# Ten warm-up matmuls for twelve, two first heads on ScalarE for one, and new position tables in a planned attention and mixture-of-experts kernel

## The chip, the cores and the metric

One Trainium2 chip, all 8 cores: each core takes one sequence of the batch (512 tokens of 128 features) with its own copy of the weights, and no core waits for another. The metric is the device time of the slowest core in microseconds; the profile is taken on that core. A change of about 2% (2.25 us here) is the bound of what is called faster or slower.

## The reference

```
x = layernorm(x)                          # no weights
a = layernorm(x) * ln_w + ln_b            # 512 x 128
q, k, v = a @ wq, a @ wk, a @ wv          # 16 heads of 8
w = softmax(causal(q k^T / sqrt(8)))
x1 = x0 + ((w v) @ wo + x)                # x0 is the input
xn2 = layernorm(x1)
gate = xn2 @ W_gate ; keep the two largest of 8, softmax over them
y = mean over experts of mask * (relu(xn2 @ W1 + b1) @ W2 + b2)
out = x1 + y
```

Everything is float32. All eight experts are computed for all tokens (128 to 512 to 128 features) and weighted by the mask.

## The kernel before, in words

Each engine runs a plan, a list of steps. The functions tensor_plan, scalar_plan, vector_plan and pool_plan give each step a due position and sort by it; a table for each engine (TENSOR_MOVED, SCALAR_MOVED, VECTOR_MOVED, POOL_MOVED, lines 148 to 747) replaces the position of single steps. The engines work through their own list in order and meet only at semaphores, so a step that waits holds everything behind it on its engine. The plan is fixed before the launch.

The steps that matter here, with the lines that issue them:

- WARM n (L1627): n matmuls of the identity with itself, which compute nothing that is used. Each shows as two records. Plan: 12 at the very start, then 2, 2, 3 and 4 between the first real steps.
- YT 0 (PE L1637): two transposes of the normalized input. ScalarE (L1280) and VectorE (L1409) apply ln_w and ln_b to one half each. KP 0 (PE L1649, L1651) makes the first keys and waits for the weights wqkv, which a DMA on ScalarE's queue brings (L1268, behind three smaller ones); QP 0 (L1655) makes the queries.
- KS g (PE L1670, L1673) spreads the keys of four heads, group g, to rows of 32; QS does the same for queries. The keys of group 0 and 1 of the first half of the tokens are written straight to the operand kz, one head at a time: head h goes to ScalarE if h < KZ_SCALAR[g] (step KZ, L1303) and otherwise to VectorE (step KS, L1437). The other groups are copied by ScalarE (L1313) and then spread by DMAs that SyncE issues (L1170, four for each group).
- MX (PE L1689, VectorE L1475): a first pass of scores, from which VectorE takes each row's maximum; NMT (L1699, L1701) puts the negated maximum into the query operand; Q2 (ScalarE L1324) copies it. ST (PE L1715) are the scores again, EX (ScalarE L1332) their exponentials, PM (GpSimd L1239) the causal mask on the diagonal blocks, PV (PE L1732) the product with the values. There are 8 stages (4 groups of heads for each half of the tokens); two PSUM banks hold ST, so ST n waits for EX n-2.
- W n: the expert weights come in 16 pieces through four buffers w_raw. W n on ScalarE (L1344) or VectorE (L1483) rounds piece n to w_hi, W n on GpSimd (L1245) makes the rest w_lo; SyncE loads piece n+4 (L1178, L1180) after that, and between these loads it issues the DMAs of kz.
- XR (GpSimd L1224, L1227, L1231) makes the residual of one half of the tokens.
- L1 n, HID n, HL n, L2 n: 56 chunks of the expert layers, three matmuls for each L1 (L1783 to L1785) and L2 (L1801 to L1804); HID (ScalarE L1373, L1377 or VectorE L1564, L1568) is the relu, HL (GpSimd or VectorE L1132) the low part. CB n (VectorE L1593) weights a sum by the mask, which goes by DMA to DRAM and back (MKT, then L1143 and L1150).
- X1 1, XN2 1 (VectorE L1508 to L1519, with a power of GpSimd L1249), X2T 1 (PE L1616 from xr): the second layernorm of the second half of the tokens, on which the rest of the expert layers hangs.
- OT, OA, OB: the result; the last matmuls are L1816.

Of the kernel before, what the change touches and what calls it, by code (L numbers as in the profile page):

```python
# [131 lines left out]
def mx_slots():  # L132
# [44 lines left out]
    ('ST', 1, 0, 0): 4.0094,  # L177
    ('VP', 0): 4.2856,
    ('KS', 0, 256, 256): 4.5618,
    ('ST', 1, 1, 0): 6.0486,  # L180
    ('QS', 0, 256, 256): 6.3243,
    ('MX', 2, 2, 0): 6.3703,
    ('MX', 3, 0, 0): 6.4162,
    ('ST', 1, 2, 0): 6.5081,
# [42 lines left out]
    ('ST', 4, 0, 1): 15.9493,
    ('KS', 3, 256, 256): 15.9839,
    ('MX', 5, 2, 1): 16.0185,
    ('ST', 4, 1, 0): 16.0876,  # L230
    ('QS', 3, 256, 256): 16.1566,
    ('MX', 5, 3, 0): 17.5757,
    ('MX', 5, 3, 1): 18.2844,
# [41 lines left out]
    ('MX', 7, 2, 1): 25.148,
    ('ST', 6, 1, 0): 25.3184,
    ('MX', 7, 3, 0): 25.4888,
    ('NT', 4): 25.5046,
# [1 line left out]
    ('ST', 6, 1, 1): 25.5125,  # L280
    ('ST', 6, 2, 0): 26.5581,
    ('PV', 5, 0): 26.656,
    ('PV', 5, 1): 26.7529,
# [65 lines left out]
    ('L1', 21): 45.8625,
    ('L1', 22): 45.8655,  # L350
    ('L2', 13): 45.8716,
    ('L1', 23): 46.4934,
# [5 lines left out]
    ('L2', 17): 47.4682,
    ('MKT', 1): 47.6124,
    ('L2', 18): 47.7565,  # L360
    ('L1', 26): 47.8989,
# [1 line left out]
    ('L1', 28): 48.1345,
    ('L2', 19): 48.2275,
    ('L2', 20): 50.1839,
    ('L1', 29): 51.396,
    ('L1', 30): 51.4087,
    ('L1', 31): 52.3505,
    ('L2', 21): 52.4612,
    ('L1', 32): 52.572,  # L370
    ('L1', 33): 53.1898,
    ('L2', 22): 53.8076,
    ('L1', 34): 57.766,
# [1479 lines left out]
```

## Time and profile before

| | us |
|---|---|
| median of 3 runs (112.27 to 119.39) | 112.49 |
| the profiled execution, slowest core | 112.44 |
| its span, first to last instruction, core 0 | 110.7 |
| around the span | 1.74 |
| spans of the other cores | 109.0 to 110.6 |
| PE busy in the span | 105.3 (95%) |
| VectorE, GpSimd, ScalarE busy | 91.8, 89.9, 78.0 |

Busy PE counts a matmul from its start to its modelled end, and the ends overlap; a matmul of 256 columns shows 0.28 us and the next one starts 0.12 us later. So PE's share says little, and the starts of consecutive rows say more. Times below are from the start of each core's own span.

### The profile page before, as it was taken

What the parts mean: (1) busy time and instruction counts of PE and PEld (TensorE: products, weight loads), DVE (VectorE), ACT (ScalarE), POOL (GpSimd) and SP (SyncE); (2) the same over time, 40 slices, a digit from 0 to 9 for tenths busy, and PEclk for the clock granted to TensorE, in tenths of its full rate; (3) what the DMA queues carried; (4) which work ended last, traced back from release to release, by engine and by line L of the source; (5) the groups of instructions that cost most, each with busy time, mean ns of one, the idle gap of its engine ahead of it and who ended that gap; (6) DMA issues with size and microseconds to landing.
All of it is one profiled execution on the core that took longest, in us unless ns stands there. A gap on an engine that the chain in (4) does not pass through costs nothing.

```text
span 110.7 us, 2787 instructions; the slowest of 8 cores (109.0 to 110.7 us)
## 1 busy us (share of the span) xinstructions
PE 105.3 (95%) x852; PEld 92.2 (83%) x852; DVE 91.8 (83%) x302; ACT 78.0 (70%) x187; POOL 89.9 (81%) x117
## 2 busy tenths in 40 slices
PE   4999999999999999999999997999999999999991
PEld 4998788888978786768977997999999988988890
DVE  5857959898989998795899698899998967788881
ACT  0516588898799984899786695886988789948100
POOL 6595968999946499977797977599999989969940
DMA  3695021011546340671230147100026000000003
GB/s 64 123 243 147 0 56 36 12 36 36 131 141 162 84 89 4 181 145 55 95 90 14 34 121 294 30 0 3 6 87 289 8 0 0 0 6 0 0 0 95
DMA packets 9053, 8.07 MB, mean 73 GB/s; under 512 B 1304, under 2 KB 7504, under 8 KB 9040
## 3 DMA queue, kind: packets, MB, share of 16 engines
q1 hardware_dynamic: 8320, 7.58, 24.6%
q10 hardware_dynamic: 720, 0.33, 1.4%
q8 instruction: 7, 0.11, 0.5%
q14 instruction: 6, 0.05, 0.2%
HBM read 6.84 MB, written 0.28 MB: 64 GB/s over the span
## 4 chain that ended last, share of the span: by engine, by line
PE 70%; DMA 12%; POOL 7%; SPq 3%; issue 2%; DVE 2%; ACT 2%; DVEq 0%; POOLq 0%
PE st_ps L1627 7%; PE st_ps L1715 6%; DMA junk<-masks 6%; PE pv_ps L1732 5%; PE shared L1783 5%; DMA w_raw<-in_w_dram 5%; PE shared L1689 5%; PE shared L1785 4%; PE shared L1784 4%; PE pv_ps L1804 3%; PE st_ps L1804 3%; PE pv_ps L1802 3%; PE pv_ps L1801 3%; PE st_ps L1801 3%; PE st_ps L1802 3%
## 5 line engine op out<-in xcount | busy, mean ns | idle before, releaser
L1475 DVE CUSTOM_DVE_ANT_0 junk<-shared,mask 128x384 f32<-128x384 f32 (+2 forms) x64 | 28.2, 486 | 3.7 <-PE shared L1689 2.5
L1332 ACT ACTIVATE p<-st_ps 128x384 f32<-128x384 f32 (+1 forms) x48 | 24.1, 528 | 5.0 <-PE st_ps L1715 4.6
L1245 POOL TENSOR_TENSOR w_lo<-w_raw,w_hi 128x512 fp32r<-128x512 f32 x16 | 21.0, 1319 | 2.3 <-ACT w_hi L1344 1.5
L1239 POOL TENSOR_SCALAR_AFFINE_SELECT p<-p 128x256 f32<-128x256 f32 x32 | 13.3, 433 | 6.5 <-ACT p L1332 6.5
L1689 PE MATMUL shared<-kz,q 128*128 128x512 f32 (+3 forms) x49 | 18.1, 402 | 0.1
L1715 PE MATMUL st_ps<-q,kz 128*128 128x256 f32 x96 | 18.1, 281 | 0.0
L1715 PEld LDWEIGHTS st_ps<-q,kz 128*128 128x128 f32 x96 | 15.4, 189 | 2.7 <-ACT p L1332 1.1
L1132 POOL TENSOR_TENSOR kz<-p,kz 128x256 fp32r<-128x256 f32 (+1 forms) x15 | 14.1, 961 | 1.0 <-ACT p L1377 1.0
L1783 PE MATMUL shared<-x,w_lo 128*128 128x256 f32 (+1 forms) x44 | 13.7, 312 | 0.0
L1132 POOL TENSOR_TENSOR kz<-early,kz 128x256 fp32r<-128x256 f32 x15 | 12.1, 819 | 1.4 <-DVE early L1568 1.2
L1784 PE MATMUL shared<-x,w_hi 128*128 128x256 f32 (+1 forms) x44 | 13.0, 295 | 0.0
L1785 PE MATMUL shared<-x,w_hi 128*128 128x256 f32 (+1 forms) x44 | 13.0, 295 | 0.0
L1132 POOL TENSOR_TENSOR kq<-p,q 128x256 fp32r<-128x256 f32 (+1 forms) x12 | 11.5, 972 | 0.6 <-ACT p L1377 0.6
L1732 PE MATMUL pv_ps<-p,v_op 128*32 128x256 f32 (+1 forms) x192 | 10.7, 349 | 0.3 <-POOL p L1239 0.3
L1373 ACT ACTIVATE kz<-shared,b_t 128x256 fp32r<-128x256 f32 (+1 forms) x17 | 8.5, 502 | 3.1 <-PE shared L1785 1.9
L1627 PE MATMUL st_ps<-ident 128*128 128x128 f32 x46 | 8.6, 354 | 1.6 <-POOL ident L1197 1.6
L1689 PEld LDWEIGHTS shared<-kz,q 128*128 128x128 f32 x49 | 8.7, 188 | 1.7 <-DVE qn L1475 0.9
L1627 PEld LDWEIGHTS st_ps<-ident 128*128 128x128 f32 x46 | 8.1, 267 | 1.6 <-POOL ident L1197 1.6
L1377 ACT ACTIVATE p<-shared,b_t 128x256 f32<-128x256 f32 (+1 forms) x17 | 9.0, 529 | 0.0
L1783 PEld LDWEIGHTS shared<-x,w_lo 128*128 128x128 f32 x44 | 8.3, 188 | 0.8 <-DVE early L1568 0.2
L1564 DVE TENSOR_SCALAR kz<-shared,b_t 128x256 fp32r<-128x256 f32 (+1 forms) x15 | 7.4, 495 | 1.5 <-PE shared L1785 1.4
L1784 PEld LDWEIGHTS shared<-x,w_hi 128*128 128x128 f32 x44 | 8.3, 190 | 0.3
(160 smaller groups left out, 301.2 us busy)
## 6 DMA issues: line engine op xcount, KB each, us to landing
w_raw<-in_w_dram SPq DMA_DIRECT2D x16, 256.0 KB, 4.2
p<-masks SPq DMA_DIRECT2D x2, 768.0 KB, 7.5
kz<-x SPq DMA_DIRECT2D x24, 32.0 KB, 1.9
junk<-masks SPq DMA_DIRECT2D x2, 256.0 KB, 6.0
wqkv_s<-in_wqkv_dram ACTq DMA_DIRECT2D x1, 192.0 KB, 4.2
early<-in_x_dram SPq DMA_DIRECT2D x1, 128.0 KB, 4.2
out_dram<-xr SPq DMA_DIRECT2D x1, 128.0 KB, 1.9
early<-in_x_dram ACTq DMA_DIRECT2D x1, 64.0 KB, 3.0
```

The source lines that it names most:

```text
L1132: engine.tensor_tensor(h_lo[n % RING][:, 0:tokens], hr[n % RING][:, 0:tokens], h_hi[n % RING][:, 0:tokens].bitcast(F32), ALU.subtract).the ...
L1239: g.affine_select(out=v, in_=v, compare_op=ALU.is_ge, fill=0.0, base=0, pattern=[[0, 2], [1, P]], channel_multiplier=-1).then_inc(p_masked, 1)
L1245: g.tensor_tensor(w_lo[:, n, part], w_raw[:, step[1] % WRAW, :], w_hi[:, n, part].bitcast(F32), ALU.subtract).then_inc(w_lo_ready, 1)
L1332: a.activation(p[:, s % 2, h, 4 * u:4 * u + w // P, :].rearrange("p b q -> p (b q)"), st_ps[:, n % 2, 0:w], ACT.Exp, scale=scale).then_inc ...
L1475: last = v.tensor_tensor_reduce(out=junk[:, n % 2, part], in0=bank_of(step)[:, part], in1=mask[:, S - w:S], op0=ALU.add, op1=ALU.min, scal ...
L1627: t.matmul(st_ps[:, 1, 0:P], ident[:, :], ident[:, :], start=True, stop=True)
L1689: last = t.matmul(bank_of(step)[:, at:at + len(heads) * w].rearrange("p (h k) -> p h k", k=w), q1[:, g, i * P:(i + 1) * P], kz[:, g, heads ...
L1715: last = t.matmul(st_ps[:, n % 2, at:at + tiles * P], kz[:, g, h, j * P:(j + 1) * P], q2[:, s % 2, first:first + tiles * P], start=True, s ...
L1732: last = t.matmul(pv_ps[R * h:R * h + R, s % 2, first:first + tiles * P], v_op[:, j, HG * g + h, :], p[:, s % 2, h, 4 * u + at // P:4 * u ...
L1783: t.matmul(bank, w1_of(w_lo, e, c), x2_hi[:, cols], start=True, stop=False)
L1784: t.matmul(bank, w1_of(w_hi, e, c), x2_lo[:, cols], start=False, stop=False)
L1785: t.matmul(bank, w1_of(w_hi, e, c), x2_hi[:, cols], start=False, stop=True).then_inc(l1_filled, 1)
```

## The change

Three edits. The first WARM step has 10 matmuls in place of 12. KZ_SCALAR is [2, 4] in place of [1, 4]: head 1 of group 0 goes to ScalarE, which does KZ 0 1 behind QS 0, and VectorE does two heads in place of three. The tables get new positions, which reorder steps on all four engines. Computation, buffers and DMAs stay the same, and so do the lists of steps apart from the new KZ 0 1. The PSUM banks that VP 0, KS 0, QS 0, KS 1, NT 0, NMT 6, AT 0 and a few more take turn with the new order.

```
-KZ_SCALAR = [1, 4]
+KZ_SCALAR = [2, 4]
...
-WARM = 12
+WARM = 10
...
 TENSOR_MOVED
-    ('ST', 0, 3, 0): 1.7975,
     ('MX', 2, 0, 0): 1.7989,
     ('KP', 1): 2.0521,
     ('NMT', 1): 3.822,
+    ('ST', 0, 3, 0): 3.8342,
...
+    ('KS', 1, 256, 256): 4.182,
+    ('QS', 0, 256, 256): 4.2165,
...
-    ('KS', 1, 256, 256): 8.1542,
...
+    ('QS', 1, 256, 256): 12.1404,
...
-    ('QS', 1, 256, 256): 13.8411,
...
-    ('ST', 3, 3, 0): 14.3783,
     ('PV', 2, 0): 14.5296,
     ('PV', 2, 1): 14.5296,
     ('MX', 5, 0, 0): 14.5928,
     ('MX', 5, 0, 1): 15.5941,
+    ('ST', 3, 3, 0): 15.5948,
...
     ('PV', 4, 0): 22.4499,
     ('PV', 4, 1): 22.4658,
+    ('PV', 4, 2): 22.4738,
+    ('PV', 4, 3): 22.4778,
...
-    ('PV', 4, 2): 23.3075,
-    ('PV', 4, 3): 23.3306,
...
 SCALAR_MOVED
-    ('QS', 0, 0, 256): -0.954,
+    ('QS', 0, 0, 256): -0.9556,
+    ('KZ', 0, 1): -0.9507,
...
+    ('KS', 1, 256, 256): 7.0379,
...
-    ('KS', 1, 256, 256): 10.2776,
...
+    ('W', 4): 14.5779,
...
-    ('W', 4): 15.8935,
...
 VECTOR_MOVED
-    ('W', 0): 5.6534,
...
+    ('W', 0): 7.0984,
...
     ('X1', 1, 3): 45.4609,
-    ('HL', 13): 46.1612,
     ('CB', 0): 46.8614,
+    ('HL', 13): 46.9594,
     ('XN2', 1): 47.0574,
...
 POOL_MOVED
-    ('W', 0): 7.4933,
     ('PM', 1, 1): 7.5095,
...
     ('PM', 1, 3): 8.25,
...
+    ('W', 0): 9.3959,
...
-    ('W', 4): 17.2111,
-    ('PM', 4, 0): 17.4802,
-    ('PM', 4, 1): 19.3034,
-    ('PM', 4, 2): 19.4086,
+    ('W', 4): 18.4297,
     ('XR', 1): 19.5138,
+    ('W', 5): 19.5269,
+    ('PM', 4, 0): 19.5401,
+    ('PM', 4, 1): 19.5664,
+    ('PM', 4, 2): 19.619,
     ('PM', 4, 3): 19.7242,
-    ('W', 5): 19.7242,
...
 def scalar_plan():
     plan = [("CONST",), ("YT", 0), ("KP", 0), ("QP", 0), ("KZ", 0, 0), ("QS",) + SPREADS[0]]
-    plan += [("KZ", 0, h) for h in range(1, KZ_SCALAR[0])] + spreads(2)[:1] + spreads(1) + [("Q2", 0)]
-    rules = [(-1.0 + 0.01 * n, step) for n, step in enumerate(plan)]
+    plan += spreads(2)[:1] + spreads(1) + [("Q2", 0)]
+    rules = [(-1.0 + 0.01 * n, step) for n, step in enumerate(plan)] + [(-0.96, ("KZ", 0, h)) for h in range(1, KZ_SCALAR[0])]
```

In the expert layers after X2T 1, L1 and L2 steps change places by one to four positions, and GT 1 comes four chunks earlier; on ScalarE HID 6 goes ahead of MKT 0, on VectorE GE 0 goes ahead of HID 3.

## Rows read from the trace of the kernel before

**Rows 1.** Part 4 of the page, shares of the chain that ended last.
```profile
PE 70%; DMA 12%; POOL 7%; SPq 3%; issue 2%; DVE 2%; ACT 2%; DVEq 0%; POOLq 0%
```
**Rows 2.** Spans and granted clock of two of the cores.
```profile
core 0: 110.7 us, clock 1.000
...
core 3: 110.6 us, clock 1.000
```
**Rows 3.** Timeline of PE on core 0, first 8 us: start, us, what, idle before.
```profile
1.58 5.49 PE L1627 MATMUL st_ps<-ident 128*128 128x128 f32 x24 [1.58 <-POOL ident L1197]
6.86 0.42 PE L1637 MATMUL pv_ps<-ident,early 128*128 128x128 f32 x1
...
7.29 0.61 PE L1627 MATMUL st_ps<-ident 128*128 128x128 f32 x4
7.99 0.46 PE L1649 MATMUL pv_ps<-early,wqkv_s 128*128 128x128 f32 x2
```
**Rows 4.** Timeline of PE: three rows of core 3, then two of core 6.
```profile
1.58 4.45 PE L1627 MATMUL st_ps<-ident 128*128 128x128 f32 x24 [1.58 <-POOL ident L1197]
...
8.91 0.49 PE L1649 MATMUL pv_ps<-early,wqkv_s 128*128 128x128 f32 x2 [2.21 <-DMA wqkv_s<-in_wqkv_dram]
...
107.56 0.61 PE L1816 MATMUL shared<-ident,o_sb 128*128 128x128 f32 x4
...
7.16 0.46 PE L1649 MATMUL pv_ps<-early,wqkv_s 128*128 128x128 f32 x2
...
105.81 0.61 PE L1816 MATMUL shared<-ident,o_sb 128*128 128x128 f32 x4
```
**Rows 5.** Timeline of VectorE and ScalarE on core 0, 5 to 13 us.
```profile
5.51 0.60 DVE L1429 TENSOR_SCALAR early<-early,mv,rs 128x128 f32<-128x128 f32 x2
...
10.09 1.52 DVE L1437 TENSOR_SCALAR kz<-shared,ones_rows 32x256 fp32r<-32x256 f32 x3
11.82 0.29 DVE L1475 CUSTOM_DVE_ANT_0 junk<-shared,mask 128x128 f32<-128x128 f32 x1 [0.21 <-PE shared L1689]
...
12.22 0.47 ACT L1313 ACTIVATE x<-shared,ones_rows 128x256 fp32r<-128x256 f32 x1 [1.30 <-PE shared L1673]
12.59 1.93 ACT L1303 ACTIVATE kz<-shared,ones_rows 32x256 fp32r<-32x256 f32 x4
```
**Rows 6.** Timeline of PE on core 0, score and value steps and one L1.
```profile
17.11 0.77 PE L1715 MATMUL st_ps<-q,kz 128*128 128x256 f32 x4
...
26.81 0.57 PE L1715 MATMUL st_ps<-q,kz 128*128 128x256 f32 x4
...
41.85 1.07 PE L1732 MATMUL pv_ps<-p,v_op 128*32 128x256 f32 x16 [0.27 <-POOL p L1239]
...
80.01 0.39 PE L1783 MATMUL shared<-x,w_lo 128*128 128x256 f32 x1
```
**Rows 7.** Timeline of VectorE on core 0, one row at stage 5's begin.
```profile
31.69 0.56 DVE L1475 CUSTOM_DVE_ANT_0 junk<-shared,mask 128x384 f32<-128x384 f32 x1 [0.52 <-issue]
```
**Rows 8.** Timeline of GpSimd on core 0, 33 to 42 us.
```profile
33.10 1.29 POOL L1245 TENSOR_TENSOR w_lo<-w_raw,w_hi 128x512 fp32r<-128x512 f32 x1 [0.61 <-ACT w_hi L1344]
...
38.20 0.71 POOL L1224 TENSOR_TENSOR rs<-rs_in,half_neg 128x2 f32<-128x2 f32 x1
...
41.38 0.42 POOL L1239 TENSOR_SCALAR_AFFINE_SELECT p<-p 128x256 f32<-128x256 f32 x1
```
**Rows 9.** Timeline of VectorE and PE on core 3, 67 to 70 us.
```profile
67.63 0.41 DVE L1132 TENSOR_TENSOR kz<-early,kz 128x256 fp32r<-128x256 f32 x1
68.13 0.48 DVE L1593 SCALAR_TENSOR_TENSOR attn<-st_ps,b_t,junk 128x256 f32<-128x256 f32 x1
68.62 1.03 DVE L1519 TENSOR_SCALAR xr<-x,mv,rs 128x128 f32<-128x128 f32 x2
...
69.80 0.41 PE L1616 MATMUL shared<-ident,xr 128*128 128x128 f32 x2 [0.46 <-DVE xr L1519]
```

More of the change, by code:

```diff
@@ L174 @@
     ('NMT', 1): 3.822,
+    ('ST', 0, 3, 0): 3.8342,
     ('QP', 1): 3.8463,
     ('MX', 2, 1, 0): 3.8706,
[L177 to L184, printed above, removed]
+    ('KS', 0, 256, 256): 3.94,
+    ('VP', 0): 4.1647,
+    ('MX', 2, 2, 0): 4.1734,
+    ('ST', 1, 0, 0): 4.1777,
+    ('KS', 1, 256, 256): 4.182,
+    ('QS', 0, 256, 256): 4.2165,
+    ('ST', 1, 1, 0): 5.3487,
+    ('MX', 3, 0, 0): 6.3818,
+    ('ST', 1, 2, 0): 6.3933,
     ('MX', 2, 3, 0): 6.5797,
     ('PV', 0, 1): 7.05,
-    ('NMT', 2): 7.1281,
-    ('MX', 3, 1, 0): 7.3212,
+    ('MX', 3, 1, 0): 7.2641,
     ('ST', 1, 3, 0): 7.5143,
-    ('KS', 1, 256, 256): 8.1542,
-    ('VP', 1): 8.2181,
-    ('ST', 2, 0, 0): 8.2812,
+    ('MX', 3, 2, 0): 7.7861,
+    ('NMT', 2): 8.051,
     ('MX', 3, 3, 0): 8.427,
-    ('NT', 0): 8.431,
-    ('MX', 3, 2, 0): 8.5808,
+    ('NT', 0): 8.5933,
+    ('VP', 1): 8.6058,
+    ('ST', 2, 0, 0): 8.6307,
     ('ST', 2, 1, 0): 8.6806,
@@ L225 @@
     ('ST', 4, 0, 0): 15.8798,
+    ('ST', 4, 0, 1): 15.8972,
     ('MX', 5, 2, 0): 15.9147,
[L227 to L233, printed above, removed]
+    ('KS', 3, 256, 256): 16.0271,
+    ('MX', 5, 2, 1): 16.0401,
+    ('MX', 5, 3, 0): 16.053,
+    ('ST', 4, 1, 0): 16.9916,
+    ('QS', 3, 256, 256): 17.9301,
+    ('MX', 5, 3, 1): 18.1156,
+    ('NT', 1): 18.3011,
     ('ST', 4, 1, 1): 18.3178,
-    ('NT', 1): 18.3511,
-    ('MX', 6, 0, 0): 18.4228,
+    ('MX', 6, 0, 0): 18.4362,
     ('ST', 4, 2, 0): 18.5546,
@@ L274 @@
     ('ST', 6, 0, 1): 24.9313,
[L275 to L278, printed above, removed]
+    ('MX', 7, 2, 1): 25.3659,
+    ('ST', 6, 1, 0): 25.3897,
+    ('MX', 7, 3, 0): 25.4135,
     ('MX', 7, 3, 1): 25.5085,
[L280 to L283, printed above, removed]
+    ('ST', 6, 1, 1): 25.5102,
+    ('NT', 4): 26.1074,
+    ('ST', 6, 2, 0): 26.7045,
+    ('PV', 5, 0): 26.7287,
+    ('PV', 5, 1): 26.7893,
     ('ST', 6, 2, 1): 26.8499,
@@ L340 @@
     ('L2', 8): 38.4744,
-    ('L2', 9): 38.4755,
-    ('L1', 18): 38.4767,
+    ('L1', 18): 38.4749,
+    ('GT', 1): 38.4752,
+    ('L2', 9): 39.8591,
     ('L1', 19): 41.2431,
-    ('L2', 10): 41.2534,
     ('L1', 20): 41.3254,
-    ('GT', 1): 42.1024,
+    ('L2', 10): 42.1024,
+    ('L1', 21): 42.4909,
     ('L2', 11): 42.8793,
     ('L2', 12): 45.8595,
[L349 to L352, printed above, removed]
+    ('L1', 22): 45.8632,
+    ('L2', 13): 45.864,
     ('L2', 14): 47.1153,
+    ('L2', 15): 47.1288,
+    ('L1', 23): 47.1424,
     ('L1', 24): 47.1696,
-    ('L2', 15): 47.2893,
-    ('L2', 16): 47.4091,
     ('L1', 25): 47.4449,
[L358 to L361, printed above, removed]
+    ('L1', 26): 47.5286,
+    ('MKT', 1): 47.5495,
+    ('L2', 16): 47.5705,
     ('L1', 27): 48.0414,
[L363 to L373, printed above, removed]
-    ('L1', 35): 57.8927,
-    ('L2', 23): 57.9168,
-    ('L1', 36): 57.9188,
-    ('L2', 24): 57.9248,
+    ('L1', 28): 48.053,
+    ('L2', 17): 48.0647,
+    ('L2', 18): 48.1228,
+    ('L1', 29): 48.1287,
+    ('L1', 30): 48.1316,
+    ('L2', 19): 48.1345,
+    ('L2', 20): 51.6148,
+    ('L1', 31): 51.8208,
+    ('L2', 21): 51.8796,
+    ('L1', 32): 54.8066,
+    ('L2', 22): 55.3061,
+    ('L1', 33): 55.8056,
+    ('L1', 34): 56.8046,
+    ('L2', 23): 57.8037,
+    ('L1', 35): 57.8434,
+    ('L1', 36): 57.8831,
+    ('L1', 37): 57.9288,
+    ('L2', 24): 57.9308,
     ('L2', 25): 57.9329,
-    ('L1', 37): 57.9409,
-    ('L1', 38): 58.8259,
+    ('L1', 38): 58.5966,
+    ('L1', 39): 59.2604,
     ('L2', 26): 59.6949,
     ('L2', 27): 59.7134,
-    ('L1', 39): 59.7319,
     ('L1', 40): 60.081,
-    ('L2', 28): 60.43,
+    ('L2', 28): 61.1613,
     ('L2', 29): 62.2416,
@@ L515 @@
     ('EX', 7, 3, 1): 32.2058,
+    ('HID', 6): 32.5133,
     ('MKT', 0): 32.8208,
-    ('HID', 6): 33.1282,
     ('OC', 7): 33.2819,
@@ L620 @@
     ('HID', 2): 33.9025,
-    ('W', 11): 34.9179,
-    ('HID', 3): 35.3291,
-    ('NT', 5): 35.3374,
-    ('GE', 0): 35.3458,
-    ('HL', 1): 37.5623,
-    ('HID', 4): 39.7287,
-    ('NT', 6): 39.8191,
-    ('HID', 5): 39.8281,
-    ('HL', 5): 39.8371,
+    ('GE', 0): 36.6951,
+    ('NT', 5): 37.3357,
+    ('HID', 3): 37.429,
+    ('W', 11): 37.5534,
+    ('HL', 1): 37.5845,
+    ('HID', 4): 38.3306,
+    ('HID', 5): 38.828,
+    ('NT', 6): 39.3255,
+    ('HL', 5): 41.1886,
     ('HID', 7): 43.0517,
```

348 lines of the change are left out of this document (175 added, 173 removed).

## The prediction

> **What bounds the kernel now.** I read the chain that ended last, then the spans of all cores, then PE's timeline on several cores, and only then the other engines. PE carries 70% of the chain [rows 1]: after the start its list runs almost without a break to the end, so there are three places where time can go: before the first real matmul, in PE's small waits, and in the tail, which the change leaves alone.
>
> The start has two different bounds on different cores. On core 0 the 24 records of the twelve warm-ups begin at 1.58, the first transpose at 6.86, and the first keys (KP 0) at 7.99 [rows 3]: PE's own queue is late. On core 3 PE has finished its warm-ups by 6.03 (1.58 + 4.45), and then stands idle 2.21 us for the DMA of wqkv; KP 0 starts at 8.91 [rows 4]. Core 5 shows the same wait, core 1 a shorter one. From KP 0 to the last matmuls core 3 takes 107.56 - 8.91 = 98.65 us and core 6 takes 105.81 - 7.16 = 98.65 us [rows 4]. That equality says two things: what a core loses at the start it carries to its end, and the rest of the program has the same length on both. The time is that of the slowest core, and core 0 (110.7) and core 3 (110.6) are level [rows 2], for different reasons.
>
> **Two warm-ups fewer.** On core 0 24 records take 6.86 - 1.58 = 5.28 us, 0.22 each [rows 3]. Two matmuls are four records, 0.88 us. The transposes' input is complete at 5.51 + 0.60 = 6.11, its first half 0.3 earlier [rows 5], so the transposes can start at 1.58 + 20 x 0.22 = 5.98 and the first keys come about 0.7 us earlier; I keep 0.18 of the 0.88 for the next filler, whose four records took 0.61 at the faster pace [rows 3] and may still run at the slower one. On core 3 the gain is nothing: it waits for a DMA that no edit touches, and fewer warm-ups only lengthen its idle time. So the slowest core goes from 110.7 to 110.6: -0.1 us. Between 0 and -0.7 if the DMA is early everywhere.
>
> The warm-ups are there for TensorE's clock. On core 0 a record takes 0.22 us, the pace of 1.2 GHz, and four records of the same step take 0.61 from 7.29 on, the pace of 2.4 GHz; on core 3 the 24 records took 4.45 together, so its clock rose inside the warm-ups [rows 3, 4]. (The granted clock over the whole span reads 1.000 on both cores [rows 2]: the column doesn't show the slow start.) After its 2.21 us of idling core 3 runs KP 0 in 0.49, against 0.46 on core 6: it kept the higher level. So I price the clock at nothing and keep a rival for it. The Trainium skill, "TensorE: Matmul & The Clock Gate", section "What's actually happening", speaks against the edit: the throttled state is the default and activity releases it, so less work ahead of the keys can let the rise come later. By that rule the edit could cost time on the cores that wait; the trace agrees that the level differs from core to core at the same instant, and shows no core on which 2.21 us of idling undid it.
>
> **The second head on ScalarE.** VectorE's three heads took 1.52 us [rows 5], 0.51 each; two take 1.01. KZ 0 1 takes about 0.48 on ScalarE (1.93 for four), and lies in the 1.30 us that ScalarE waited before the copy at 12.22 [rows 5]. What is late next: VectorE's first maximum at 11.82 waited 0.21 for PE, not for VectorE [rows 5], and PE reaches it after its fillers. From there VectorE works through four heads in a row. So the half microsecond ends in front of a matmul that comes when it came. The bank of KS 2 comes free earlier, which helps only a copy with slack behind it. I take 0, between -0.2 and +0.2 (the size of VectorE's wait for PE).
>
> **The tables, 15 to 30 us.** ST 0 2 and ST 0 3 stood together and took 0.77 for four records, where the same shape takes 0.57 unhindered [rows 6]: the second waits for an exponential. It moves behind NMT 1, so 0.2 is free; but the value step PV 0 behind them waits for GpSimd's masks, and XR 0 stands in front of two of those as before. I take -0.1, between -0.2 and +0.3. KS 1 of the second half is made and copied several steps earlier, so SyncE issues its four DMAs and the next weight loads earlier; against that W 0, which frees the first buffer, goes on GpSimd from ahead of PM 1 1 to behind PM 1 3.
>
> **The tables, 30 to 56 us.** Two waits go. VectorE lost 0.52 before the first maximum of stage 5 [rows 7], because PE did ST 3 3 and PV 2 first; ST 3 3 now follows MX 5 0. And PV 4 waited 0.27 on PE for the last mask of its stage [rows 6]: GpSimd began XR 1 at 38.20, and PM 4 3, whose exponentials were long there, got its turn at 41.38 [rows 8]. XR 1 and W 5 now go ahead of all four masks, into time in which GpSimd waited for work. XR 1 costs 41.38 - 38.20 = 3.18, W 5 1.29, a mask 0.42 [rows 8]. If W 4 ends where it did (33.10 + 1.29 = 34.39), the last mask is done at 34.39 + 3.18 + 1.29 + 4 x 0.42 = 40.5, against 41.8 before: 1.3 us of margin. I take -0.3 for VectorE's gap and -0.3 for PV 4: -0.6. The bounds: -1.3, if the whole margin reaches PE, to +0.6, if one wait of VectorE's size comes back elsewhere.
>
> **X2T 1.** On core 3 PE waited 0.46 for VectorE's XN2, which came behind HL 13 (0.41) and CB 0 (0.48) [rows 9]. HL 13 moves between CB 0 and XN2. If CB 0's mask is already there, order doesn't matter: 0. If CB 0 waits for its DMA, HL 13 no longer hides in that wait: +0.41. On core 3 CB 0 began right behind HL 13, so its mask landed before 68.13; I take +0.2.
>
> **The rest of the expert layers.** PE's waits here are small: an L1 that shows 0.39 where 0.28 is usual [rows 6], some five such places between 76 and 83 us, none after that. The new order of L1 and L2 can remove or add a few: -0.2, between -0.6 and +0.4.
>
> The sum: -0.1 + 0 - 0.1 - 0.6 + 0.2 - 0.2 = -0.8. The profiled execution took 112.44 (span 110.7 and 1.74 around it), which is 0.05 under the median of the runs; 112.44 - 0.8 = 111.6 us. All lower ends together give -0.7 - 0.2 - 0.2 - 1.3 + 0 - 0.6 = -3.0, all upper ends 0 + 0.2 + 0.3 + 0.6 + 0.41 + 0.4 = +1.9.
>
> **The rivals.** (a) The start counts in full: wqkv lands on every core before PE is ready, so the slowest core also gains 0.7. Core 0 and core 6 speak for it, cores 1, 3 and 5 against it. 111.6 - 0.6 = 111.0.
>
> (b) Slower: GpSimd's long block is late. XR 1 and W 5 (3.18 + 1.29 = 4.47) now stand ahead of the masks of stage 4. W 4 waits for ScalarE, which had it waiting 0.61 already [rows 8], and that for a weight load which W 0, now later, releases. If W 4 slips by more than the margin of 1.3 us, PV 4 becomes later than before, and the maxima and exponentials of the next stages queue behind PE. A slip of 2.5 us costs 1.2; with VectorE's 0.3 not gained, -0.1 - 0.1 + 1.2 + 0.2 - 0.2 = +1.0: 113.4 us. For it: GpSimd works 89.9 of 110.7 us, in order. Against it: loads now start earlier, as KS 1's DMAs no longer hold SyncE.
>
> (c) Slower: the clock rises later. On a core that waits for wqkv, PE may reach KP 0 at the lower level. From KP 0 at 7.99 to the first maximum at 11.82 core 0 takes 3.8 us, most of it PE's own stream; at half the pace up to 3.3 more: 111.6 + 3.3 = 114.9 us. It decides if the clock has not risen before KP 0 on the last core.
>
> (d) The moves cancel: each wait removed is found again one step later, 112.4 us.
>
> **How the numbers follow.** Forecast 0.52, (a) 0.15, (b) 0.17, (c) 0.06, (d) 0.10. The forecast's own range is 110.8 to 112.3. The full range reaches to (a) and its lower neighbours and to (b): 110.2 to 113.5. Faster by over 2% means under 110.2; that needs (a) and the lower end of the 30 to 56 us term together: 0.10. Slower by over 2% means over 114.7, which is (c) and a small part of (b): 0.07. Within 2%: 0.83. Two per cent is about what a measurement of this kernel tells from no change.
>
> **What would show each step.** In the changed kernel 20 records of L1627 before the first L1637; KP 0 on core 0 near 7.3 and on the cores that wait still near 8.9, with the idle time there longer by up to 0.4; on the slowest core the stretch from KP 0 to the last L1816 about 0.7 shorter than 98.65. L1437 with two records and VectorE's first L1475 still waiting for PE. No wait for GpSimd before PV 4, and XR 1 starting near 34. XN2 up to 0.4 later against CB 0. Wrong would be: KP 0 early on every core (a), GpSimd's masks of stage 4 later than 41.8 against KP 0 (b), matmuls behind KP 0 at twice their duration (c).

## The result and the profile after

The changed kernel takes 112.78 us in the median of 20 executions, the kernel before 112.27 in the same comparison: ratio 1.0041, 95% interval 1.0022 to 1.006. So the change costs about 0.46 us (112.27 x 0.0041), where the forecast was a gain of 0.8. The ratios here and below, but not the medians, leave out executions more than 1.5% above the fastest of the same kernel, in most of which some core's TensorE clock had fallen.

The chain that ended last, in the page of the changed kernel, against [rows 1]:

```profile
PE 74%; DVE 12%; DMA 7%; issue 3%; ACT 1%; POOL 0%; DVEq 0%; POOLq 0%
```

VectorE has gone from 2% to 12% and GpSimd from 7% to nothing: something of VectorE now stands in PE's way. The spans of two cores, the slowest and one beside it, against [rows 2]:

```profile
core 2: 111.1 us, clock 1.000
core 3: 110.9 us, clock 1.000
```

Which part of the program has become longer is read from PE's rows at three places of each core, KP 0, X2T 1 and the last matmul. On core 2 (rows of PE's timeline, the middle two further down):

```profile
1.57 4.64 PE L1630 MATMUL st_ps<-ident 128*128 128x128 f32 x20 [1.57 <-POOL ident L1200]
...
108.13 0.61 PE L1819 MATMUL shared<-ident,o_sb 128*128 128x128 f32 x4
```

Twenty records of warm-up take 4.64 there. Differences of start times, worked out from such rows of all eight cores (a median is the mean of the fourth and fifth):

```
                                  before               after
KP 0 starts at                    7.16 to 8.91         6.63 to 8.04
KP 0 to X2T 1, median             60.9                 60.3
X2T 1 to MKT 1                    7.3 on six cores     8.27 on six, 7.62 on two
X2T 1 to L1 31                    10.4 on six          12.1 to 12.2 on six, 11.6 on two
X2T 1 to the last L2              36.6 on six          38.1 on five, 37.5 to 38.5
```

By the medians, the program up to X2T 1 gains 1.3 us (0.8 at the start, 0.55 behind it), more than the forecast had hoped. Behind X2T 1 it loses 1.8 us up to L1 31, of which 0.3 comes back by the last L2: 1.5 in all, in a stretch where the forecast had a gain of 0.2. These are PE's rows there on core 2:

```profile
75.41 0.28 PE L1788 MATMUL shared<-x,w_hi 128*128 128x256 f32 x1
76.24 0.38 PE L1769 MATMUL shared<-ident,m_tok 128*8 128x128 f32 x2 [0.56 <-DVE m_tok L1557]
...
77.27 0.38 PE L1786 MATMUL shared<-x,w_lo 128*128 128x256 f32 x1 [0.30 <-DVE p L1571]
```

MKT 1 (L1769) waits 0.56 for m_tok, the last of VectorE's gate steps, and L1 27 behind it 0.30 for HID 23, which stands behind those steps in VectorE's list. What VectorE and GpSimd did at that time, core 2 of the changed kernel (VectorE's timeline, then GpSimd's):

```profile
71.90 0.71 DVE L1542 TENSOR_TENSOR gsel<-gate,top 128x16 f32<-128x16 f32 x1
72.53 0.78 DVE L1543 TENSOR_TENSOR gate<-gate,top 128x16 f32<-128x16 f32 x1
73.23 0.47 DVE L1596 SCALAR_TENSOR_TENSOR o_sb<-st_ps,b_t,p 128x256 f32<-128x256 f32 x1
...
74.17 1.24 DVE L1551 TENSOR_TENSOR gsel<-gexp,gsel 128x16 f32<-128x16 f32 x1
75.45 0.17 DVE L1553 TENSOR_REDUCE gsum<-gsel 128x2 f32<-128x16 f32 x1
```

```profile
71.84 1.43 POOL L1135 TENSOR_TENSOR kz<-p,kz 128x256 fp32r<-128x256 f32 x2
73.24 0.73 POOL L1135 TENSOR_TENSOR kq<-p,q 128x256 fp32r<-128x256 f32 x1
73.93 1.45 POOL L1248 TENSOR_TENSOR w_lo<-w_raw,w_hi 128x512 fp32r<-128x512 f32 x1
```

The same three steps on core 3 of the kernel before:

```profile
73.48 0.23 DVE L1539 TENSOR_TENSOR gsel<-gate,top 128x16 f32<-128x16 f32 x1
73.64 0.16 DVE L1540 TENSOR_TENSOR gate<-gate,top 128x16 f32<-128x16 f32 x1
...
75.14 0.18 DVE L1548 TENSOR_TENSOR gsel<-gexp,gsel 128x16 f32<-128x16 f32 x1 [0.45 <-ACT gexp L1358]
```

Steps on 16 columns that took 0.16 to 0.23 us take 0.71, 0.78 and 1.24, and each ends with the GpSimd instruction that was running when it came: L1542 at 72.61, where the first of GpSimd's two steps ends (71.84 + 1.43 / 2 = 72.56); L1543 at 73.31, the second at 73.27; L1551 at 75.41, W 13 at 73.93 + 1.45 = 75.38. These VectorE steps read two operands from SBUF, the on-chip memory, and none from PSUM, where matmuls leave their results. CB 2 (L1596), which reads one of its two from PSUM, runs through GpSimd's step in its usual 0.47, and a reduction of one operand takes 0.17. The Trainium skill, "SBUF — State Buffer", section "SBUF: two separate sides", says why: VectorE, for an operation with two SBUF inputs, and a GpSimd operation that reads SBUF share one pair of ports, which whoever starts first holds for the whole instruction, while the other waits. The trace agrees to 0.05 us in all three rows. So do the traces of all twenty kernels of this study: in them these three steps ran 960 times (both halves of the tokens, eight cores), 305 of these took over 0.3 us, and each of the 305 ended 0.02 to 0.04 us behind the end of a GpSimd instruction. None of the 960 ended more than 0.02 us ahead of the end of a GpSimd instruction that had begun over 0.06 us before it.

The kernel before was not free of this. On its core 0, the slowest, two of the three steps were long already:

```profile
73.11 0.77 DVE L1540 TENSOR_TENSOR gate<-gate,top 128x16 f32<-128x16 f32 x1
...
74.76 0.70 DVE L1548 TENSOR_TENSOR gsel<-gexp,gsel 128x16 f32<-128x16 f32 x1
```

The slowest core of the changed kernel loses a further 0.45 us in the tail, by the same kind of step. This is VectorE's last addition of 512 columns, on core 2 and then on core 3:

```profile
104.96 1.25 DVE L1600 TENSOR_TENSOR attn<-attn,o_sb 128x512 f32<-128x512 f32 x1
...
105.10 0.69 DVE L1600 TENSOR_TENSOR attn<-attn,o_sb 128x512 f32<-128x512 f32 x1
```

GpSimd's last three HL steps take 2.31 us on core 2 and end at 105.66, inside the long row; on core 3, where VectorE's row is short, they take 2.81. From the last L2 to the last matmuls core 2 takes 1.68 us, core 3 takes 1.21.

### The profile page after: what moved, and what is told of

It is laid out like the page before. It is cut to its first block, busy times and chain, and to the rows that moved or that the text cites. A ratio compares the mean times of both kernels' runs of the same rounds, so it can differ in the third digit from the quotient of the medians.

```text
span 111.1 us, 2779 instructions; the slowest of 8 cores (109.1 to 111.1 us)
## 1 busy us (share of the span) xinstructions
PE 104.0 (94%) x848; PEld 91.0 (82%) x848; DVE 92.9 (84%) x301; ACT 77.9 (70%) x188; POOL 88.4 (80%) x117
## 4 chain that ended last, share of the span: by engine, by line
PE 74%; DVE 12%; DMA 7%; issue 3%; ACT 1%; POOL 0%; DVEq 0%; POOLq 0%
PE st_ps L1718 10%; PE shared L1692 10%; PE pv_ps L1735 7%; PE st_ps L1630 6%; DMA junk<-masks 5%; PE shared L1786 4%; PE shared L1788 4%; PE shared L1787 4%; PE shared L1619 3%; PE st_ps L1804 2%; PE pv_ps L1807 2%; PE pv_ps L1805 2%; PE pv_ps L1804 2%; PE st_ps L1805 2%; PE st_ps L1807 2%
## 5 line engine op out<-in xcount | busy, mean ns | idle before, releaser
L1692 PE MATMUL shared<-kz,q 128*128 128x512 f32 (+3 forms) x49 | 17.1, 393 | 0.4 <-DVE qn L1478 0.3
L1242 POOL TENSOR_SCALAR_AFFINE_SELECT p<-p 128x256 f32<-128x256 f32 x32 | 12.5, 411 | 5.5 <-ACT p L1335 5.5
L1135 POOL TENSOR_TENSOR kz<-p,kz 128x256 fp32r<-128x256 f32 (+1 forms) x15 | 13.6, 922 | 1.6 <-ACT p L1380 1.6
L1135 POOL TENSOR_TENSOR kq<-p,q 128x256 fp32r<-128x256 f32 (+1 forms) x12 | 10.9, 921 | 0.6 <-ACT p L1380 0.6
L1630 PE MATMUL st_ps<-ident 128*128 128x128 f32 x42 | 7.8, 349 | 1.6 <-POOL ident L1200 1.6
L1630 PEld LDWEIGHTS st_ps<-ident 128*128 128x128 f32 x42 | 7.3, 263 | 1.6 <-POOL ident L1200 1.6
```

The costliest lines, as they stand in the source:

```text
L1135: engine.tensor_tensor(h_lo[n % RING][:, 0:tokens], hr[n % RING][:, 0:tokens], h_hi[n % RING][:, 0:tokens].bitcast(F32), ALU.subtract).the ...
L1242: g.affine_select(out=v, in_=v, compare_op=ALU.is_ge, fill=0.0, base=0, pattern=[[0, 2], [1, P]], channel_multiplier=-1).then_inc(p_masked, 1)
L1630: t.matmul(st_ps[:, 1, 0:P], ident[:, :], ident[:, :], start=True, stop=True)
L1692: last = t.matmul(bank_of(step)[:, at:at + len(heads) * w].rearrange("p (h k) -> p h k", k=w), q1[:, g, i * P:(i + 1) * P], kz[:, g, heads ...
```

## The experiments

Eighteen runs, each of an edit of one of the two kernels; two of them repeat an earlier one on another chip. Each ratio is to the kernel before, run beside it on the same chip. "Old" and "new" are the orders of the kernel before and of the changed one.

### Which part loses

**e1_late_back**: the changed kernel with the old order from X2T 1 on, on all engines. **e2_late_only**: the reverse. The order behind X2T 1 is taken over step by step; of e1's edit:

```diff
 TENSOR_MOVED
-    ('GT', 1): 38.4752,
-    ('L2', 9): 39.8591,
+    ('GT', 1): 42.1024,
+    ('L2', 9): 38.4749,
...
 POOL_MOVED
-    ('W', 13): 53.5477,
-    ('HL', 22): 53.7858,
+    ('W', 13): 53.7858,
+    ('HL', 22): 53.5477,
```

> The changed kernel, with the order of the steps from X2T 1 on taken from the kernel before, on all four engines (PE and ScalarE from X2T 1, VectorE from XN2 1, GpSimd from X1 1). Theory T (the new order behind X2T 1 costs about 1.5 us; all that is ahead of X2T 1 gains about 1): the stretch from X2T 1 to the last matmul falls from 39.3 to 37.8 us on most cores, X2T 1 stays near 67 to 68, and the time is 111.3 us (1.0 below before, 1.5 below after). Rival R1 (GpSimd and VectorE can't take the work earlier, whatever the order): the stretch stays near 39.3 and the time near 112.8. Rival R2 (HL 13 behind CB 0 makes the loss): also 112.8, since HL 13 stays where the change put it.

> The kernel before, with only the order of the steps from X2T 1 on taken from the changed kernel, on all four engines. Theory T: X2T 1 stays at 68 to 69.8, the stretch behind it grows from 37.8 to about 39.3, the time is 113.7 us (1.5 above before). Rival R1 (the old early part brings X2T 1 late enough that the engines keep up): the stretch stays near 37.8 and the time at 112.3.

Measured: e1 111.63 us, ratio to before 0.9912 (0.9885 to 0.9939); e2 113.67, ratio 1.0083 (1.0052 to 1.0115). X2T 1 to the last L2 is 36.6 on six cores of e1 (37.2 and 37.3 on two), 38.0 to 38.4 on e2's. The loss goes wherever the late order goes, whatever stands ahead of it: R1 and R2 fall.

**e3_hl13_back**: the changed kernel, VectorE's HL 13 ahead of CB 0 again.

```diff
-    ('CB', 0): 46.8614,
-    ('HL', 13): 46.9594,
+    ('CB', 0): 46.9594,
+    ('HL', 13): 46.8614,
```

> The changed kernel, with only HL 13 on VectorE put back ahead of CB 0. Theory T: HL 13 (0.41 us) goes into CB 0's wait for its mask (0.74), X2T 1 comes 0.4 earlier and what is behind it is as slow as before: 112.5 to 112.8 us, 0 to 0.3 below after. Rival R2 (this one move makes the loss): 111.6 us or less.

Measured: 112.76, ratio 1.0024 (0.9996 to 1.0052), 0.2 us under the changed kernel's 1.0041, which the two intervals do not tell from nothing: inside T's range, and R2 falls again. The wait that HL 13 no longer fills is there, on core 3 of the changed kernel, against [rows 9]:

```profile
66.95 0.48 DVE L1596 SCALAR_TENSOR_TENSOR attn<-st_ps,b_t,junk 128x256 f32<-128x256 f32 x1 [1.63 <-DMA junk<-masks]
67.35 0.41 DVE L1135 TENSOR_TENSOR kz<-early,kz 128x256 fp32r<-128x256 f32 x1
67.68 0.60 DVE L1522 TENSOR_SCALAR xr<-x,mv,rs 128x128 f32<-128x128 f32 x2
...
68.43 0.41 PE L1619 MATMUL shared<-ident,xr 128*128 128x128 f32 x2 [1.47 <-DVE xr L1522]
```

CB 0 waits 1.63 us for its mask, and HL 13 (67.35) comes behind that wait, ahead of XN2.

### PE's order or GpSimd's

**e5_pe_back**: the changed kernel with PE's old order from X2T 1 on (GT 1, L2 9 and so on as in the first half of e1's edit). **e6_pool_back**: with the last four lines of e1's edit and nothing else, HL 22 ahead of W 13. **e8_free_port**: GpSimd kept clear of VectorE's gate; the low parts of chunks 18, 19, 20 and 22 are left out but for 8 columns.

```diff
 POOL_MOVED
-    ('W', 12): 49.827,
+    ('W', 12): 59.0625,
...
 hidden_lo
-            tokens = CHUNKS[n][4]
+            tokens = 8 if n in (18, 19, 20, 22) else CHUNKS[n][4]
```

> The changed kernel, with only TensorE's order from X2T 1 on taken from the kernel before; ScalarE, VectorE and GpSimd keep the new order. Theory T2 (TensorE's list is what was changed for the worse: GT 1 four chunks earlier, L1 19 behind it, L1 23 later): X2T 1 to L1 31 falls from 12.15 us to 10.4 to 10.9, and the time is 111.4 us. Rival R3 (VectorE's small gate steps are held by whatever GpSimd runs at that moment, and GpSimd's order with W 13 ahead of HL 22 decides): MKT 1 keeps 8.27 behind X2T 1, the time stays within 0.5 of 112.7.

> The changed kernel, with only GpSimd's order back: HL 22 ahead of W 13. Rival R3: VectorE's gate step that took 1.25 us takes 0.7 or less, m_tok and MKT 1 come 0.5 to 0.6 earlier (8.27 to 7.7 behind X2T 1), what waits for HID 23 too; the time falls by 0.5 to 1.0, to 111.7 to 112.2. Theory T2: less than 0.3 of difference.

> The changed kernel, with GpSimd kept free of long work while VectorE does the gate: W 12, W 13 and W 14 on GpSimd go behind HL 28, and HL 18, 19, 20 and 22 do 8 columns in place of 256 (the low parts of these chunks are left out for the other columns). TensorE's, VectorE's and ScalarE's lists are the changed kernel's. Rival R3 (VectorE's two-operand steps wait for the GpSimd instruction in progress): VectorE's gate steps that took 0.68, 0.77 and 1.25 us take 0.16 to 0.25, m_tok is done some 1.5 us earlier, TensorE has no gap ahead of MKT 1, and X2T 1 to L1 31 falls from 12.15 to 10.5 to 11.0. Theory T2 (TensorE's order by itself): the gate steps may be shorter, but TensorE's gaps stay, X2T 1 to L1 31 at 11.7 or more.

On this chip single cores ran at a lower clock in many executions of these kernels (next group), so the times (114.17, 113.14 and 114.20, ratios 1.0089, 1.0002 and 1.0135) are no measure of the order, and the times expected for e5 and e6 were missed. The traces are: distances from X2T 1 on each core, with e18 (below) for the fourth corner.

```
                                      MKT 1            L1 31         last L2
old order on all engines (before)     7.3 on six       10.4 on six   36.6 on six, 37.2, 37.35
all new (after)                       8.27 on six      12.2 on six   38.1 on five, 37.5 to 38.5
new, but PE old (e5)                  7.3 to 8.7       11.3 on five  37.2 on four, 37.5 to 38.6
new, but GpSimd old (e6)              7.54 on all      11.1 on all   37.05 on all
old, but GpSimd new (e18)             7.3 on six       10.4 on six   36.6 on six, 37.2, 37.4
new, GpSimd kept clear (e8)           6.9 on six       10.2 on six   36.9 to 37.2
```

One exchange of two GpSimd steps, put back, takes away 1.0 of the 1.5 us; all eight cores of e6 stand at 37.05. That HL 22 itself comes earlier can't be the reason: the 1.0 is there at L1 31, and L2 22, which needs HL 22, comes behind L1 31 in PE's list. The gate step on core 2 of e6 (VectorE, GpSimd):

```profile
73.44 0.16 DVE L1551 TENSOR_TENSOR gsel<-gexp,gsel 128x16 f32<-128x16 f32 x1
...
72.48 0.75 POOL L1135 TENSOR_TENSOR kq<-p,q 128x256 fp32r<-128x256 f32 x1
74.35 0.79 POOL L1135 TENSOR_TENSOR kq<-p,q 128x256 fp32r<-128x256 f32 x1 [1.12 <-ACT p L1380]
75.11 2.72 POOL L1248 TENSOR_TENSOR w_lo<-w_raw,w_hi 128x512 fp32r<-128x512 f32 x2
```

GpSimd stands idle for 1.12 us ahead of HL 22, and VectorE's L1551 falls into that hole and takes 0.16. The changed kernel has W 13 in the hole. What looked like an idle engine filled was the gap that the gate needed. With GpSimd cleared (core 0 of e8, VectorE) all three steps are short and MKT 1 waits for nothing:

```profile
70.85 0.17 DVE L1544 TENSOR_TENSOR gsel<-gate,top 128x16 f32<-128x16 f32 x1
70.94 0.17 DVE L1545 TENSOR_TENSOR gate<-gate,top 128x16 f32<-128x16 f32 x1
...
71.88 0.17 DVE L1553 TENSOR_TENSOR gsel<-gexp,gsel 128x16 f32<-128x16 f32 x1
```

PE's list is the changed kernel's there, and L1 31 stands at 10.2, ahead of the old order's 10.4: T2, PE's order by itself, falls. (e8 leaves out work and has W 12 to W 14 late, so its last column is no price.) But e5's row says that PE's order has its part in it: with that old, MKT 1 is at 7.3 on five cores even with W 13 in front, and at 7.4 to 8.7 on the other three. So e5 missed both expectations, R3's 8.27 for MKT 1 and T2's 10.4 to 10.9 for L1 31. Within the new order W 13 beside the gate is the cause of 1.0 us; the 0.45 that e6 keeps (37.05 less 36.6) has L1542 and L1543 still waiting for GpSimd, 0.70 and 0.77 on the same core, and wasn't taken apart further.

**e18_swap_only**: the kernel before with the exchange alone.

```diff
-    ('HL', 22): 52.5863,
-    ('W', 13): 53.5477,
+    ('HL', 22): 53.5477,
+    ('W', 13): 52.5863,
```

> The kernel before, with one exchange on GpSimd: W 13 ahead of HL 22. In the changed kernel that exchange made 1.0 us. Theory R3 (the long step is in progress when VectorE's gate steps come): MKT 1 some 0.4 to 0.7 later on most cores (7.33 to 7.9), X2T 1 to the last L2 at 37.2 to 37.6, the time 112.6 to 113.2. If it only hurts together with GT 1's new place: 36.6 as before, 112.2.

Measured: 112.36, ratio 1.0018 (0.999 to 1.0047). Six cores are untouched; two have MKT 1 at 8.06. Its second alternative held on six cores. On the other two the gate is late already (L1540 takes 0.77 on core 1), and there W 13, from 74.94 to 76.22, holds the gate's last step, m_tok (L1554, from 75.45), for 0.81 in place of 0.25. So the exchange costs only where the gate comes under W 13. That in the changed kernel GT 1's new place brings it there is argued, not shown: no run moved GT 1 alone.

### The start: ten or twelve warm-ups

**e4_warm_only** is the kernel before with ten, **e10_warm12** the changed kernel with twelve.

```diff
-WARM = 12
+WARM = 10
```

> The kernel before, with only ten warm-up matmuls for twelve. The prediction took -0.1 us for this (the slowest core waits for wqkv anyway): 112.2. If wqkv is late on other cores in each run and mostly early, as the starts of the changed kernel suggest: -0.3 to -0.7, 111.6 to 112.0, with KP 0 on the cores that don't wait at 7.1 for 7.6 to 8.0. If the clock rises later for it: KP 0 to X2T 1 longer than 61.2 on some core, 112.6 or more.

> The changed kernel with twelve warm-up matmuls, all else as changed: what the two fewer are worth in it. Theory C: 112.7 to 113.1 us, 0.0 to 0.3 above the changed kernel's quiet executions (cores that find their weights in time start 0.3 to 0.7 later), and none with a core at 0.985. If the two matmuls are worth nothing either way: as the changed kernel, 112.6 to 112.8.

Measured: e4 112.44, ratio 0.997 (0.9941 to 0.9998); e10 113.42, ratio 1.0102 (1.007 to 1.0135), against the changed kernel's 1.0041. So two matmuls are worth 0.3 us in the one kernel and 0.7 in the other, with intervals of 0.3 and 0.4 us either way, and e10 is above its expectation. But four of e4's twelve executions, 113.51 to 115.26, had one or two cores at a lower clock.

**e7_early_only** takes e1 and e3 together: the change's early part alone, ten warm-ups. **e9_early_warm12** is the same with twelve. **e13** and **e14** are these two once more, now on one chip; **e15_filler4** has ten and two more fillers.

```diff
-    plan = [("WARM", WARM), ("YT", 0), ("WARM", FILLER), ("KP", 0), ("QP", 0), ("WARM", FILLER)]
+    plan = [("WARM", WARM), ("YT", 0), ("WARM", 4), ("KP", 0), ("QP", 0), ("WARM", FILLER)]
```

> The changed kernel with the old order from X2T 1 on (as the first run of this study) and HL 13 ahead of CB 0 as well: the early part of the change alone. If the 0.74 us that CB 0 waits for its mask can take HL 13 (0.41): 0.3 under that run, 110.9 to 111.2 us. If its mask is there in time because the early steps now end otherwise: the same as that run, 111.3 to 111.6. Both kernels, before and changed, are slower than either.

> The early part of the change alone (old order from X2T 1 on, HL 13 ahead of CB 0), with twelve warm-up matmuls in place of ten. In the same kernel with ten, three cores of the profiled execution stood 1.87 to 2.90 us idle before KP 0 and then ran at a granted clock of 0.5 for some 5 us; KP 0 to X2T 1 took 62 us there. Theory C (the clock falls in that wait when fewer matmuls stand ahead of it): no core has a mean clock under 0.99 in most executions, KP 0 to X2T 1 is 59.5 to 60.5 on all, and the time is 111.0 to 111.5, some 1 us below before. Rival: the clock falls whatever the warm-ups (a matter of that chip): single cores at 0.97 to 0.985 as with ten, 113 to 114.

> The early part of the change alone, with ten warm-up matmuls, beside the same with twelve on one chip: what two matmuls do to the clock. Theory C (a long wait for wqkv with fewer matmuls ahead of it lets the clock fall): in this kernel one to three core executions in twenty show a mean clock of 0.97 to 0.985 and end 2 to 4 us later; executions without such a core take 110.7 to 111.3 us, 0.3 to 0.7 less than with twelve. Rival (the falls belonged to the earlier chip): none here.

> The early part of the change alone, with twelve warm-up matmuls, on the same chip as the one with ten. Theory C: at most one core execution in fifty below 0.99, 111.4 to 111.8 us in nearly all executions. Rival: as often as with ten.

> The early part of the change alone, with ten warm-up matmuls, and four filler matmuls for two between the transposes and KP 0: PE's idle time before KP 0 is shorter by 0.44 us on a core that waits for wqkv, and KP 0 comes 0.3 later on a core that doesn't. If what counts is the length of that wait: fewer cores below 0.99 than with ten warm-ups and two fillers, quiet executions 111.0 to 111.5. If the warm-ups themselves count, as many as with two.

Measured:

```
                      chip  median   ratio (interval)           cores under 0.99
e7  ten               A     114.25   1.0136 (1.0088 to 1.0183)  8 of 48
e5 to e8, all ten     A                                         35 of 272
before, twelve        A     112.53                              3 of 184
e9  twelve            B     111.60   0.9954 (0.9929 to 0.9978)  4 of 96
e13 ten               C     111.75   0.9936 (0.9903 to 0.997)   3 of 96
e14 twelve            C     111.88   0.9946 (0.9911 to 0.998)   0 of 96
e15 ten, four fillers C     111.70   0.9962 (0.9933 to 0.9991)  0 of 96
```

(The last column counts cores over all executions.) e13 and e14 differ in the two matmuls alone, on one chip: 0.1 us by the ratios, 0.6 by the medians of the executions in which no core fell (111.28 and 111.88). e7 missed its expectation by 3 us; e9, e14 and e15 came 0.1 to 0.2 us above theirs, and e13 had fewer falls than expected. On core 7 of e7's profiled execution, KP 0's row of PE and then stretches of 2 us (columns: PE busy, granted clock, DMA share, GB/s):

```profile
9.50 0.38 PE L1652 MATMUL pv_ps<-early,wqkv_s 128*128 128x128 f32 x1 [2.49 <-DMA wqkv_s<-in_wqkv_dram]
```

```profile
6.00:8.00 2.00, 1.01 (x7) 1.00 0.81 236
8.00:10.00 2.00, 0.50 (x3) 0.94 0.93 293
10.00:12.00 2.00, 2.00 (x9) 0.50 0.22 67
12.00:14.00 2.00, 2.00 (x16) 0.70 0.01 2
14.00:16.00 2.00, 1.77 (x13) 1.00 0.00 0
```

PE waits 2.49 us for wqkv, and behind that the granted clock is 0.50, the 1.2 GHz level, until some way into 12 to 14 us: KP 0 to X2T 1 takes 61.5 in place of 60.4. In the profiled executions of e5 to e8, eight of nine cores that waited 1.7 to 2.9 us ahead of KP 0 fell so; with twelve, of the five that waited 1.6 to 2.2 (two of the kernel before, core 3's in [rows 4], and one each of e9, e16 and e18) none did. Four of these five waited only 1.6 to 1.7 us, and a core with twelve has less time left to wait, so the runs don't tell whether the longer warm-up or the shorter wait keeps the clock. On core 3 of the kernel before, over the same time:

```profile
8.00:10.00 2.00, 1.09 (x6) 1.00 0.99 300
10.00:12.00 2.00, 1.98 (x16) 1.00 0.17 49
```

That the two matmuls, and not the chip, make the difference is supported by three chips, each with both kinds: A and C above, and that of e1 to e4, where cores fell without the rest of their die in 9 of 240 with ten (e1, e3, e4) and in 0 of 240 with twelve (before, e2). 3 against 0 of 96 on C would be thin by itself, and twelve are no guarantee (A's 3 of 184; e9, three of its four in one execution). How often it happens differs by chip. With four fillers none of 96 fell, against e13's 3: too few to tell. e9, e14 and e15 stand 0.4 to 0.6 us below the kernel before, clear of noise, and so below both kernels, but far inside 2%.

### Which early edit gains

**e16_kz_only**: the kernel before with the second head on ScalarE. **e11_middle_only**: with the new positions from stage 4 to X2T 1. **e17_first_only**: with the head and the new positions up to stage 4. One line or two of each:

```diff
-KZ_SCALAR = [1, 4]
+KZ_SCALAR = [2, 4]
...
 e11, TENSOR_MOVED
-    ('ST', 3, 3, 0): 14.3783,
+    ('ST', 3, 3, 0): 15.5941,
...
 e17, TENSOR_MOVED
-    ('KS', 1, 256, 256): 8.1542,
+    ('KS', 1, 256, 256): 4.182,
```

> The kernel before, with only the second head of the first keys given to ScalarE. The prediction took 0 for it, between -0.2 and +0.2. If VectorE's first maximum waits for PE as before: 112.1 to 112.5, KP 0 to X2T 1 at 60.9. If the half microsecond reaches PE: KP 0 to X2T 1 at 60.4, 111.8.

> The kernel before, with only the changed positions between stage 4 of the scores and X2T 1 (TensorE from MX 4 3, ScalarE from Q2 3, VectorE from MX 5 0, GpSimd from PM 3 2; HL 13 as before). The prediction took -0.6 us for this stretch (VectorE's 0.3 at stage 5, PV 4's 0.3). Theory: KP 0 to X2T 1 falls from 60.9 to 60.2 to 60.5 and the time from 112.3 to 111.7. Rival: what is won there needs the earlier part (KS 1 and the weight loads earlier): 112.2 or more, KP 0 to X2T 1 at 60.9.

> The kernel before, with the second head on ScalarE and only the changed positions up to stage 4 of the scores (TensorE up to QS 2 of the second half, ScalarE up to EX 2 3, VectorE up to MX 4 3, GpSimd up to W 3 and PM 3 1), twelve warm-ups, and the old order from there on. The prediction took -0.1 us for these positions and 0 for the head. If the half microsecond that KP 0 to X2T 1 gains comes from here: 60.4 in place of 60.9, and 111.6 to 111.8. If it needs the middle positions too: 60.9 and 112.2.

Measured: e16 112.58, ratio 1.0008 (0.9973 to 1.0042), KP 0 to X2T 1 60.9 on all cores: nothing. e11 112.53, ratio 1.0017 (0.9992 to 1.0042), that distance 60.4 to 61.8 with a median of 61.0: nothing. e17 112.79, ratio 1.0052 (1.0028 to 1.0075), 61.2 on all cores: 0.3 worse, which neither alternative had. The head and both halves of the table together (e9) make 60.4. The gain needs both halves; which pair of steps ties them wasn't taken apart.

**e12_w_late**: e9 with W 12, W 13 and W 14 on GpSimd behind HL 28 (as in e8, the low parts whole), to clear the gate for good.

> The first kernel of this call (early part alone, twelve warm-ups) with W 12, W 13 and W 14 on GpSimd behind HL 28, so that fewer long steps of GpSimd lie beside VectorE's gate steps. If they are what made MKT 1 late on some cores: MKT 1 at 6.9 to 7.3 behind X2T 1 on all cores, none at 7.5, X2T 1 to the last L2 at 36.5 or less on all, and 0 to 0.5 below the first kernel: 110.7 to 111.3. If the weights of the last experts are then late: gaps of TensorE behind L1 43, 0.5 or more above it.

Measured: 113.53, ratio 1.0106 (1.0068 to 1.0143). MKT 1 stands at 7.5 on all cores, no earlier than the 7.3 of six cores before, and from L1 47 to the last L2 PE takes 13.7 to 14.2 us for 13.0: the second alternative, in size too.

## Why the prediction was wrong, step by step

**The step that failed** is "the rest of the expert layers", taken at -0.2 with an upper bound of +0.4. It measured +1.5. The prediction counted PE's small waits in the trace of before and let "the new order of L1 and L2" remove or add a few; it never asked what GpSimd would run beside VectorE's gate steps once GT 1 moved, and never spoke of W 13 and HL 22. In their place the runs showed VectorE's gate steps held by GpSimd, 1.0 us of it by W 13 (e6). No rival had this place. Rival (b) looked at GpSimd, but at stage 4.

The trace of before had a sign of it. That "the rest of the program has the same length on both" was read from cores 3 and 6 alone, at 98.65 us; core 0, the slowest, takes 107.72 - 7.99 = 99.73. Of these 1.08 us 0.6 lie between X2T 1 and the last L2, where its gate steps took 0.77 and 0.70 (rows above). So "PE's own queue" at the start was not the only reason that core 0 was late.

**The warm-ups**, taken at -0.1 ("On core 3 the gain is nothing: it waits for a DMA that no edit touches"), came out at 0.3 (e4), 0.7 (e10 against the changed kernel) and 0.1 to 0.6 (e13 against e14): the size is open, but its reason failed. That core 3 waited 2.21 us [rows 4] was a fact of one execution. In the changed kernel it starts KP 0 at 7.13, and cores 0 and 4 are the late ones (7.37 and 8.04). Core 0's 7.37 fits the forecast "near 7.3" by luck: PE had been ready since 6.68 and waited 0.69 us for wqkv. The start differs from execution to execution, and rival (a), 0.7, was nearer to the largest of the three. Rival (c), that the clock falls, happens too, on single cores and not on most; the profiled execution of the changed kernel shows 1.000 on all eight, so it isn't what made this result slower. The step "it kept the higher level. So I price the clock at nothing" carried core 3's row over to a kernel with less work ahead of the wait. The rule of the Trainium skill, "TensorE: Matmul & The Clock Gate", section "What's actually happening", that the throttled state is the default and activity releases it, was weighed there; e7's rows went its way, with a granted clock of 0.50 behind 2.49 us of idling.

**The head on ScalarE**, 0: measured 0 (e16). VectorE's two heads and its first maximum on core 0, against [rows 5]:

```profile
9.48 1.01 DVE L1440 TENSOR_SCALAR kz<-shared,ones_rows 32x256 fp32r<-32x256 f32 x2
11.21 0.29 DVE L1478 CUSTOM_DVE_ANT_0 junk<-shared,mask 128x128 f32<-128x128 f32 x1 [0.72 <-PE shared L1692]
```

The 0.51 comes back as the wait for PE, 0.72 after 0.21.

**The tables up to X2T 1**, -0.1 and -0.6: together -0.5 to -0.55 measured, but not as the sum had it, for the first alone is +0.3 and the second alone 0. GpSimd did what was worked out (core 0, against [rows 8]):

```profile
34.13 0.72 POOL L1227 TENSOR_TENSOR rs<-rs_in,half_neg 128x2 f32<-128x2 f32 x1
...
38.63 1.48 POOL L1242 TENSOR_SCALAR_AFFINE_SELECT p<-p 128x256 f32<-128x256 f32 x4
```

XR 1 starts at 34.13, the last mask is done at 38.63 + 1.48 = 40.1 (40.5 forecast), and PE's PV 4, which waited 0.27 [rows 6], waits no longer. VectorE's gap at stage 5, 0.52 in [rows 7], is 0.30:

```profile
31.01 0.56 DVE L1478 CUSTOM_DVE_ANT_0 junk<-shared,mask 128x384 f32<-128x384 f32 x1 [0.30 <-issue]
```

**X2T 1**, +0.2: e3's time says 0.2, within the noise, and the medians from KP 0 to X2T 1 say nothing (60.3 in the changed kernel, 60.4 in e3). The cores differ. In the changed kernel CB 0 doesn't wait for its mask on cores 4, 5 and 6, and the distance is 59.8 to 60.3; on cores 2 and 3, which end last, it waits 0.74 and 1.63, and the distance is 60.85 and 61.30. In e3 all are at 60.3 to 60.8. So the bound's reason, a mask that isn't there yet, is the case on some cores, and on others the move gains, which the forecast had put at 0. The slowest core pays.

The slowest cores of the two profiles, core 0 before and core 2 after, add up so: -0.86 at the start (7.99 to 7.13), -0.42 from KP 0 to X2T 1 (61.27 to 60.85), +1.25 to the last L2 (37.22 to 38.47), and +0.45 in the tail (1.23 to 1.68), which the prediction had left alone: +0.42, against +0.46 by the ratio.

## What to carry over

A planner that fills an engine's idle hole has to ask which other engine's steps went through that hole: when steps move, list what GpSimd runs beside each short two-operand step of VectorE, by time. A stall seen on one core of one execution is no floor under the slowest core; look at all cores before costing a shortened start at nothing. Parts of a planned order don't add up: test them together before pricing one alone.

## What was unexpected of the hardware

A VectorE step of 16 columns took 0.16 or 1.24 us, by what GpSimd had begun 0.24 us before. On some cores (six of eight before) the gate slips between GpSimd's instructions, on others not, so identical cores end 0.6 us apart (36.6 and 37.2 to 37.4). And a wait of 1.7 to 2.9 us ahead of the first real matmul could leave PE at a granted clock of 0.50 with ten warm-ups ahead of it, and didn't in five waits of 1.6 to 2.2 us with twelve.
